# Softmax bias product and k scaling moved from GpSimd to the front of VectorE's step in two cross-attentions

**Profiler page.** One profiled execution on the slowest core, in us unless ns is written; L12 is line 12 of the kernel. 1 busy time (PEld: TensorE's weight loads), 2 busy tenths in 40 slices (PEclk: granted clock), 3 DMA queues, 4 the chain that ended last, 5 costly groups with the idle time before them and its releaser, 6 DMA issues.

```text
span 970.9 us, 17536 instructions
## 1 busy us (share of the span) xinstructions
PE 837.6 (86%) x4830; PEld 694.7 (72%) x4830; DVE 601.8 (62%) x1331; ACT 572.5 (59%) x1462; POOL 543.6 (56%) x579
## 2 busy tenths in 40 slices
PE   4799999999556888878878847999999997999997
PEld 3689999998443555555556536888888986788886
DVE  6877877776383333333323366788888764767765
ACT  4898888887152333333323338888888872655552
POOL 4866666665005655656546457767676656355530
PEclk9999999999757999999989969999999998999998
DMA  9220000000012444455540040111001000111101
GB/s 313 80 87 7 7 6 8 1 7 6 11 45 85 138 129 130 155 154 163 172 162 9 2 130 32 35 33 34 1 2 66 1 1 34 33 40 60 32 0 43
DMA packets 38919, 59.58 MB, mean 61 GB/s; under 512 B 7717, under 2 KB 28203, under 8 KB 38831
## 3 DMA queue, kind: packets, MB, share of 16 engines
q1 hardware_dynamic: 31631, 45.23, 14.6%
q0 software_dynamic: 7200, 13.31, 4.4%
HBM read 78.79 MB, written 12.04 MB: 94 GB/s over the span
## 4 chain that ended last, share of the span: by engine, by line
PE 63%; DVE 12%; issue 9%; POOL 7%; ACT 5%; DMA 3%; SPq 1%; DVEq 0%; POOLq 0%; ACTq 0%
PE ps L244 11%; PE ps L246 11%; PE ps L245 11%; PE ps L1067 10%; PE ps L1084 7%; PE ps L513 4%; POOL small_sb L784 3%; PE ps L563 2%; PE ps L1075 2%; PE ps L527 2%; PE ps L1054 2%; PE ps L522 1%; ACT F_sb L618 1%; DVE small_sb L699 1%; DVE small_sb L697 1%
## 5 line engine op out<-in xcount | busy, mean ns | idle before, releaser
L244 PE MATMUL ps<-R_sb 128*128 128x256 f32 (+1 forms) x808 | 289.2, 358 | 21.2 <-DVE R_sb L724 5.0
L246 PE MATMUL ps<-R_sb 128*128 128x256 f32 (+1 forms) x808 | 276.2, 342 | 0.0
L245 PE MATMUL ps<-R_sb 128*128 128x256 f32 (+1 forms) x808 | 276.2, 342 | 0.0
L244 PEld LDWEIGHTS ps<-R_sb 128*128 128x128 f32 x808 | 157.9, 195 | 38.1 <-issue 11.5
L246 PEld LDWEIGHTS ps<-R_sb 128*128 128x128 f32 x808 | 157.5, 195 | 17.1
L245 PEld LDWEIGHTS ps<-R_sb 128*128 128x128 f32 x808 | 158.3, 196 | 11.0
L784 POOL TENSOR_TENSOR small_sb<-small_sb 128x8 f32<-128x8 f32 x64 | 105.3, 1645 | 77.2 <-DVE small_sb L701 76.9
L1067 PE MATMUL ps<-F_sb 128*128 (+1 forms) x300 | 114.7, 507 | 33.7 <-issue 28.3
L917 POOL DMA_INDIRECT F_sb<-xs,x_row_sb x75 | 77.0, 1026 | 100.8 <-PE ps L1054 36.5
L618 ACT ACTIVATE F_sb<-ps,small_sb 128x128 f32<-128x128 f32 x256 | 114.5, 466 | 31.6 <-POOL small_sb L778 30.4
L1067 PEld LDWEIGHTS ps<-F_sb 128*128 128x128 f32 x300 | 53.6, 199 | 69.3 <-issue 54.5
(11 more groups left out here) (216 smaller groups left out, 1662.8 us busy)
## 6 DMA issues: line engine op xcount, KB each, us to landing
F_sb<-gu SPq DMA_DIRECT2D x75, 352.0 KB
F_sb<-wd SPq DMA_DIRECT2D x75, 176.0 KB
F_sb<-w SPq DMA_DIRECT2D x8, 770.0 KB, 4.3
F_sb<-yt SPq DMA_DIRECT2D x8, 768.0 KB, 4.6
F_sb<-wo SPq DMA_DIRECT2D x4, 1024.0 KB, 9.0
F_sb<-wvT SPq DMA_DIRECT2D x4, 512.0 KB, 6.9
F_sb<-wq SPq DMA_DIRECT2D x4, 512.0 KB, 8.1
F_sb<-wq SPq DMA_DIRECT2D x2, 1024.0 KB, 7.8
```

What stands on the lines that cost most here:

```text
L244: nc.tensor.matmul(out, lH, rH, start=start, stop=False, skip_group_check=True)
L245: nc.tensor.matmul(out, lH, rL, start=False, stop=False, skip_group_check=True)
L246: return nc.tensor.matmul(out, lL, rH, start=False, stop=stop, skip_group_check=True)
```

**Old kernel.**

- time, median of 3 runs: 970.64 us (969.86 to 971.33)
- profiled execution, its own time: 972.63 us
- span of its core in the profile: 970.9 us
- TensorE matmul busy: 837.6 us, 86%
- VectorE busy: 601.8 us, 62%
- ScalarE busy: 572.5 us, 59%
- GpSimd busy: 543.6 us, 56%
- 1/rms power on GpSimd (L784), 64 times: 105.3 us, 1645 ns each
- k scaling on GpSimd (L786), 64 times: 69.2 us, 1081 ns each
- probability scaling on GpSimd (L803), 64 times: 67.4 us, 1053 ns each

**Task.**

```python
def rmsnorm(x, g, eps=EPS):
    var = jnp.mean(jnp.square(x), axis=-1, keepdims=True)
    return x * jax.lax.rsqrt(var + eps) * g
q = (hidden_states @ Wq).reshape(B, Sq, H, D)
k = (encoder_hidden_states @ Wk).reshape(B, Skv, H, D)
v = (encoder_hidden_states @ Wv).reshape(B, Skv, H, D)
q = rmsnorm(q, gq)
k = rmsnorm(k, gk)
scores = jnp.einsum('bqhd,bkhd->bhqk', q, k) * scale
attn = jax.nn.softmax(scores, axis=-1)
out = jnp.einsum('bhqk,bkhd->bqhd', attn, v)
...
x = x + _L0_xattn_ref(_layernorm(x, axis=-1), ctx_1024, ...)
x = x + _L0_ffn_ref(_layernorm(x, axis=-1), ...)
x = x + _L1_xattn_ref(_layernorm(x, axis=-1), ctx_1024, ...)
x = x + _L1_ffn_ref(_layernorm(x, axis=-1), ...)
```

**Patch.** VectorE multiplies k of unit t-2 by its 1/rms near the front of step t, behind the normalisations due in that step. In the same step, right behind the row maximum of unit t-3, it multiplies that maximum by 1/rms of q. Before, GpSimd did the k scaling one step earlier, right behind its power, and the bias product at the front of the step. The power and the probability scaling stay on GpSimd.

```diff
@@ VectorE, step(t, b, g_)
                 t2 = ahead(L, t, 1)
                 if t2 is not None:
                     ln2_aggr(t2)
+                u = unit(L, t, g_, TR)
+                if u:
+                    n, ug, par = u
+                    eng.wait_ge(S["rms"], n + 1)
+                    nc.vector.tensor_tensor(k_tok[par], k_tok[par], rms[:, ug, HG:2 * HG].unsqueeze(2).to_broadcast([P, HG, P]),
+                                            ALU.mult).then_inc(S["k_sc"], 1)
                 w_ = whole(b, g_, 2)
                 if w_ is not None:
                     eng.wait_ge(LN["bn"], (L + 1) * TILES + w_ + 1)
@@ VectorE, the unit of SC
                     eng.wait_ge(S["s_done"], n + 1)
                     wait(eng, S["nbias"], n - 3)
                     nc.vector.tensor_reduce(nmax[:, ug, :], heads(SB), AX.X, ALU.max, negate=True).then_inc(S["nmax"], 1)
+                    eng.wait_ge(S["nmax"], n + 1)
+                    eng.wait_ge(S["rms"], n + 1)
+                    wait(eng, S["p_exp"], n - 3)
+                    nc.vector.tensor_tensor(nbias[:, ug, :], nmax[:, ug, :], rms[:, ug, 0:HG], ALU.mult).then_inc(S["nbias"], 1)
@@ GpSimd, step(t, b, g_)
-                u = unit(L, t, g_, SC)
-                if u:
-                    n, ug, par = u
-                    eng.wait_ge(S["nmax"], n + 1)
-                    wait(eng, S["p_exp"], n - 3)
-                    nc.gpsimd.tensor_tensor(nbias[:, ug, :], nmax[:, ug, :], rms[:, ug, 0:HG], ALU.mult).then_inc(S["nbias"], 1)
                 u = unit(L, t, g_, SQ)
                 if u:
                     n, ug, par = u
                     eng.wait_ge(S["eps"], n + 1)
                     wait(eng, S["p_exp"], n - 3)
                     nc.gpsimd.tensor_tensor(rms[:, ug, :], ms[:, ug, :], m_half, ALU.pow).then_inc(S["rms"], 1)
-                    eng.wait_ge(S["rms"], n + 1)
-                    nc.gpsimd.tensor_tensor(k_tok[par], k_tok[par], per_head(rms[:, ug, HG:2 * HG]), ALU.mult).then_inc(S["k_sc"], 1)
```

**After the run.** New time over old: 1.0106, so slower.

| | before | after |
|---|---|---|
| median time | 970.99 us (969.86 to 971.66) | 980.62 us (980.45 to 983.13) |
| span of the profiled execution | 970.9 us | 981.4 us |
| VectorE busy | 601.8 us | 654.2 us |
| GpSimd busy | 543.6 us | 468.0 us |
| TensorE matmul busy | 837.6 us | 840.9 us |

The change made the kernel slower: the ratio is 1.0106, with a 95% interval of 1.0087 to 1.0126.

A forecast was written before the change was run, and what follows sets the result against it. The prediction took TensorE as the limit in both attentions, with VectorE becoming as tight. Late fronts 5 us plus other late steps 2.8 us minus 3.5 us won gave +4.3 us: 975 us, range 968 to 984 us.

The forecast's parts named there:

- TensorE bounds the first attention: First attention, 110 to 160 us: TensorE busy for all 50 us, VectorE for 39.2 us, GpSimd for 32.7 us.
- VectorE becomes as tight as TensorE: Both attentions: 0.95 us more per step, some 7 us per 50, bringing VectorE to about 46.5 and 48.5 us.
- The scaling costs 0.7 us on VectorE: Each of 64 steps: k scaling estimated at 0.7 us on VectorE, from 0.43 us for half as many elements.
- Late fronts behind the combine: Six steps where VectorE is late at the front: k transposes start later, 0.6 to 1.1 us each, say 5 us.
- Seven steps of the first attention: Steps where another small VectorE operation runs late: perhaps 0.4 us each, 7 or so, 2.8 us lost.
- TensorE's 4.7 us of waits behind GpSimd: Second attention: at most 2.6 us behind late exponentials and 2.1 us behind k scaling; 3.5 us counted as won.
- The other side: Relieved GpSimd delivers sooner, scaling falls into VectorE's idle time, 4.7 us won: 966 us; chance of over 0.2% faster 0.22.

**Why the prediction was right in its direction and too small in its size.**

**The main cause.** The k scaling stands in VectorE's fixed order right ahead of the k transposes that need it, and behind whatever VectorE does late. Before, GpSimd had k ready a step ahead, and a late VectorE did not touch the k transposes. With the change TensorE waited 12.8 us for the scaling in the second attention, against 2.1 us before. That it is the place, and not the work, was shown for full steps by moving the scaling to the end of the step before, with all of VectorE's work kept: four batches with a combine took 109.5 us, against 114.1 us with the change and 109.2 us before it. (That kernel as a whole still took 982.2 us: its fills were 9.4 us longer than before the change, 3.8 us of it because TensorE ran at 1.2 GHz for 13.7 us of the first fill.) With the scaling alone on VectorE and the product left on GpSimd the kernel took 975.3 us, against 970.7 us before; its first fill lost 2.2 us and the four batches 3.3 us. The product, put on VectorE as well, adds 0.2 us to each of the three waits of a batch, as it stands ahead of the scaling in VectorE's order. Giving GpSimd back only the six scalings behind a combine brought these batches to 110.4 us. Giving it back the first five of each attention took back 1.9 of the 2.4 us that the fill of the first attention had lost, and 1.2 us in the second.

**A second cause, which was not foreseen: the two engines' SBUF operations hold each other up.** In the last three of the four batches the k scaling behind GpSimd's fold takes 1.57 us or more instead of 0.68, since the probability scaling began just ahead of it; such a batch takes 28.7 us. In the first of them the scaling happens to start together with GpSimd's and takes 0.67 us, and that batch takes 28.0 us, against 27.3 before. Which of the two is held changes from batch to batch with starts a few ns apart: with the first five scalings of each attention given back to GpSimd and these batches as they were, three of the four had the short scaling and took 28.0 us, and one the long and took 28.7 us. So of 5.0 us in these batches about 2.8 (four times 0.7) come without the stretched scaling and 2.1 (three times 0.7) with it. The bias product alone on VectorE made the kernel 0.9% slower (ratio 1.0088), though it is 0.16 us long: where it met a GpSimd operation it took 0.93 us and moved the chain to GpSimd's power back; the combine and a normalisation were stretched too, and each batch took 28.3 us. With the product given back to GpSimd behind each fold a batch took 27.8 us, so the stretched product is half of this loss and the other half stays open. The two moves do not add in the four batches: alone they cost 4.1 and 3.3 us there, together 5.0 us. With the k scaling gone from GpSimd, the product is no longer stretched (0.16 us in all steps but one).

**Step by step.**

- *TensorE bounds the first attention, and VectorE becomes as tight as TensorE after the change.* The first part holds: six batches there took 155.5 us before and 155.8 after. VectorE rose by 4.4 to 5.1 us in 50, not by 7: the product took 0.16 us and not 0.25, and VectorE's rows overlap (an operation of 0.68 us is followed by the next after 0.60), so that a sum of durations overstates what it adds. In full steps the tightness itself costs next to nothing: with the scaling at the end of the step before and the same work, six batches of the first attention took 154.7 us and four of the second 109.5 us.
- *The scaling costs 0.7 us on VectorE.* Right for 0.68 us undisturbed. That it could take 1.6 us beside GpSimd was not in the sum, although the normalisation before the change already showed both durations, 0.40 and 1.02 us.
- *Late fronts behind the combine cost about 5 us in six steps.* The mechanism was right: four of the six waits were 1.04 to 1.10 us. The first two, in the fill, were 0.42 us and none. The four batches lost 5.0 us, but that the size came out was luck: 2.1 us of it is the stretching, and 1.6 us of the waits stand behind the context split, in a step that the sum did not count.
- *Seven steps of the first attention cost 2.8 us.* The size came out by luck, in another place: its full steps lost 0.3 us, its fill 2.4 us. While the pipeline fills, VectorE has the splits of the weights between its stages, and the scaling stands behind them: one split took 2.27 us, and TensorE waited 1.20 us for the scaling that followed it. Three of the first four scalings were stretched to 1.5 us and more besides.
- *Of TensorE's 4.7 us of waits behind GpSimd 3.5 us are won.* This is the step that failed. On balance nothing was won: those waits lay mostly where the attention fills and drains (1.69 us at 587, 1.43 at 598, 1.16 at 795 us), and there the k transposes now wait for VectorE instead (2.11 us at 592, 1.44 at 802 us). The stretches before the first and behind the fifth of the adds in the second attention came out 0.45 and 0.20 us longer. Without this term the sum is +7.8 us, and the attentions lost 8.3 us. The other 2.2 us between the two profiles lie outside the attentions.
- *The other side: GpSimd, relieved, delivers so much sooner that VectorE is not late at its fronts, 966 us.* GpSimd did deliver sooner: the waits for the normalised batches went from 3.3 us in four batches to none. But the k transposes stand ahead of those in TensorE's order, so the gain was overtaken by 7.3 us of waits for the scaling.

Left open: the other half of what the bias product alone costs in a batch, and why TensorE's clock differs. The feed-forward stage between the attentions was 1.6 us longer after the change, at a mean granted clock of 0.88 against 0.89; among kernels that hardly differ in it, it took 331.4 us at 0.91 and 337.5 us at 0.88.

**What to carry to other kernels.**

Before an operation moves to another engine, ask which consumer now stands behind that engine's whole order, and look at the steps where that order runs late, at rare extra work, and at the fill, before the average load. A wait that vanishes counts as a gain only if no other wait ends at the same point just behind it. Where SBUF operations of VectorE and GpSimd can meet, price each with both of its durations, even one of 0.16 us. And before a stage's loss is laid to an order of work, compare the granted clock of that stage in both profiles.

**What the runs showed of the hardware.**

Where VectorE's k scaling and GpSimd's probability scaling met, they did not slow each other a little: one ran at its own speed and the other was held. In two batches of the kernel after, 28 us apart, the same two operations meet. GpSimd's rows and VectorE's, first batch and then second:

```profile
641.98 1.58 POOL L805 TENSOR_TENSOR F_sb<-F_sb,small_sb 128x512 f32<-128x512 f32 x1
...
669.96 1.06 POOL L805 TENSOR_TENSOR F_sb<-F_sb,small_sb 128x512 f32<-128x512 f32 x1
```

```profile
641.98 0.67 DVE L682 TENSOR_TENSOR F_sb<-F_sb,small_sb 128x512 f32<-128x512 f32 x1
...
669.99 1.58 DVE L682 TENSOR_TENSOR F_sb<-F_sb,small_sb 128x512 f32<-128x512 f32 x1
```

With both at 641.98 us VectorE kept its 0.67 us and GpSimd took 1.58 for 1.04; 30 ns behind GpSimd it was VectorE that took 1.58 us. Wherever these two started more than 20 ns apart, the earlier one kept its speed. Closer than that the recorded starts do not tell: in the kernel with the first five scalings on GpSimd, VectorE's started 10 ns behind GpSimd's at 663.53 and at 719.53 us, and took 0.68 us and 1.58 us. Such a hold is seen as a longer duration, not as idle time. The Trainium skill, page "SBUF — State Buffer", section "SBUF: two separate sides", calls the shared port pair an exclusive lock, which goes to whichever starts first, against a VectorE operation with two SBUF inputs and a GpSimd operation that reads SBUF. By that rule, the trace agrees where the starts lie further apart: reductions with one SBUF input (L707, L709) took 0.67 to 0.69 us in all 128 cases, and the products with two were stretched. Two inputs are not the only case: the normalisation (L351), which reads one large tensor and two small ones, took 1.02 us beside GpSimd for 0.40.

The k scaling itself cost 1.04 us on GpSimd and 0.68 us on VectorE, and the 128x8 power on GpSimd 1.65 us against 0.20 us for a 128x4 product there.
